# The last mixer and the last experts of a four-layer kernel, reordered

**Trace summary.** The page is one execution under the profiler, slowest core; times in us unless marked ns, Lnnn a source line. Parts: engine busy times, 40 slices in busy tenths (PEclk is TensorE's granted clock), DMA queues, the critical chain, the costliest instruction groups (busy, mean ns, idle before and its releaser), DMA issues. The chain is left out here.

```text
span 417.0 us, 7452 instructions; the slowest of 8 cores (410.0 to 417.0 us)
## 1 busy us (share of the span) xinstructions
PE 308.4 (74%) x2936; PEld 204.4 (49%) x2936; DVE 200.6 (48%) x616; ACT 165.5 (40%) x316; POOL 18.1 (4%) x33
## 2 busy tenths in 40 slices
PE   0349868876858878996877868768493998676693
PEld 0237744544526446995644445443173775552242
DVE  1447983324155434213543445436755557814553
ACT  3345431543432347553234633223254642022462
POOL 2001210000000003000000000000020001200100
PEclk9978976798998998998899898998895899955655
DMA  7999960000000000000000000000000000000000
GB/s 198 318 335 334 351 232 0 2 0 2 2 0 2 2 0 2 0 2 0 2 2 0 2 1 2 0 2 0 1 3 2 2 2 2 3 2 0 3 0 13
DMA packets 2162, 19.00 MB, mean 46 GB/s; under 512 B 208, under 2 KB 848, under 8 KB 1232
## 3 DMA queue, kind: packets, MB, share of 16 engines
q1 hardware_dynamic: 2128, 18.53, 13.6%
HBM read 18.40 MB, written 0.13 MB: 44 GB/s over the span
## 5 line engine op out<-in xcount | busy, mean ns | idle before, releaser
L262 PE MATMUL PS<-masks 128*128 128x512 bf16 x136 | 44.6, 463 | 11.7 <-PEq L102 9.5
L131 ACT ACT_TABLE_LOAD x29 | 37.2, 1283 | 20.0 <-PEq L102 19.4
L1047 ACT ACTIVATE big<-PS 128x1536 f32<-128x1536 f32 (+1 forms) x20 | 26.4, 1324 | 40.4 <-PE PS L972 40.4
L947 PE MATMUL PS<-masks 128*128 128x256 bf16 (+1 forms) x128 | 22.1, 298 | 11.4 <-DVE qk L1061 6.2
L262 PEld LDWEIGHTS PS<-masks 128*128 128x128 bf16 x136 | 14.6, 115 | 30.5 <-issue 22.4
L410 PE MATMUL PS<-w_l_mixer,R 128*128 128x128 f32 x24 | 7.2, 367 | 29.0 <-DVE R L379 19.2
L1057 DVE TENSOR_REDUCE turned<-PS 128x4 f32<-128x512 f32 (+2 forms) x24 | 20.3, 887 | 12.2 <-PE PS L956 12.2
L410 PEld LDWEIGHTS PS<-w_l_mixer,R 128*128 128x128 f32 x24 | 3.6, 153 | 35.1 <-issue 19.4
L1037 DVE COPY tmps<-PS 128x256 f32<-128x256 f32 x14 | 6.0, 425 | 30.5 <-PE PS L982 30.5
L947 PEld LDWEIGHTS PS<-masks 128*128 128x128 bf16 x128 | 10.8, 101 | 20.0 <-DVE qk L1061 9.0
L1233 ACT ACTIVATE big<-PS,w_l_attend 128x256 f32<-128x256 f32 x32 | 13.7, 477 | 11.3 <-PE PS L1201 11.3
(11 more groups left out here) (340 smaller groups left out, 601.8 us busy)
## 6 DMA issues: line engine op xcount, KB each, us to landing
w_l_up<-in_l_up SPq DMA_DIRECT2D x2, 2048.0 KB, 33.0
w_l_down<-in_l_down SPq DMA_DIRECT2D x2, 2048.0 KB, 38.2
w_l_experts<-in_l_experts SPq DMA_DIRECT2D x1, 3038.0 KB, 15.3
w_l<-in_l SPq DMA_DIRECT2D x1, 2993.5 KB, 52.1
w_l_attend<-in_l_attend SPq DMA_DIRECT2D x1, 1724.0 KB, 21.5
w_l_mixer<-in_l_mixer SPq DMA_DIRECT2D x1, 864.0 KB, 45.2
w_l_mixer<-in_l_mixer SPq DMA_DIRECT2D x1, 529.0 KB, 16.8
w_l_mixer<-in_l_mixer SPq DMA_DIRECT2D x1, 323.5 KB, 6.0
```

The costliest lines, as they stand in the source:

```text
L131: act.activation(net.scratch[:, net.tables:net.tables + 1], net.w["eps"][:, 0:1], func)
L262: pe.matmul(self.PS[:, bank, :], self.ident_bf[:], self.masks[:, 0:512].bitcast(BF16), start=True, stop=True)
L947: pe.matmul(at, net.ident_bf[:], bc(mask.unsqueeze(1), [P, 2, n]), start=True, stop=False, skip_group_check=True)
L1047: act.activation(ex[g % 2][:, :, 0:cols], PS[:, base:base + 4, 0:cols], ACT.Exp, scale=scale).then_inc(exp_ready, 1)
```

**Timings so far.**

| what | value |
|---|---|
| median of 3 runs (lowest, highest) | 417.63 us (417.27, 419.92) |
| the profiled execution's own time | 418.81 us |
| span of its slowest core, of all cores | 417.0 us, 410.0 to 417.0 us |
| PE busy over the span | 308.4 us (74%) |
| DVE, ACT, POOL busy | 200.6 (48%), 165.5 (40%), 18.1 us (4%) |
| granted TensorE clock, mean of the slowest core | 0.860 |
| 310 to 412 us: start of the pairs to the end of the experts | PE busy 77.7, DVE 54.9, ACT 37.8 us |

**Task.**

```python
# mixer (8 heads, head width 16, 64 slots), per token t of a sequence of 256
q, k, v = silu(x @ Wq), silu(x @ Wk), x @ Wv
f = sigmoid(x @ Wf1 @ Wf2)              # decay of each slot;  s = 1 - f
hk = hk * f_t + k_t (outer) s_t;  ok_t = q_t . hk        # first recurrence
qv = softmax(ok)                                          # over the 64 slots
hv = hv * f_t + s_t (outer) v_t;  ov_t = qv_t . hv        # second recurrence
out = rmsnorm(ov * sigmoid(x @ Wg1 @ Wg2)) @ Wo
# experts: top 2 of 8 by sigmoid scores, hidden width 176, weights in bf16
y = sum over chosen e of (relu((x * score_e) @ up_e) ** 2) @ down_e
out = y + (relu(x @ shared_up) ** 2) @ shared_down        # float32
```

**Modification.** In the mixer: keys are projected first and the pairs of levels 0 to 3 start as soon as four of the seven packed key copies are there; the value projections move from `l3proj` and `l3tree` into the softmax; 1 - f is computed by a second sigmoid with scale -1, and copied by GpSimd; `cross(0)` moves ahead of `turn(1)`, and PSUM is zeroed behind `cross(1)` in bf16; `grow(l + 1)` stands ahead of `weigh(l)`; the second recurrence takes the levels in the order 0, 1, 6, 2, 7, 3, 4, 5, so that the two unmasked levels, evicted by ScalarE, lie between masked ones, evicted by VectorE, with two PSUM sets in place of three; its first two levels read the softmax from PSUM. The norm behind `l3wo` reads PSUM. In the experts: two experts form a pair; the token weights are spread over partitions by matmuls with a broadcast stationary operand and multiplied with the transposed input, in place of scaling and transposing rows for each expert; relu, square and eviction handle a pair at a time; the shared up projection comes ahead of the routing; the sum over experts is made by matmuls with the identity in PSUM. The core of the diff:

```diff
-            pe.matmul(PS[0:16, 4, 0:TOK], w["L3a_wf1"][:], net.UT[:], start=True, stop=True).then_inc(narrow, 1)
-            pe.matmul(PS[0:16, 5, 0:TOK], w["L3a_wg1"][:], net.UT[:], start=True, stop=True).then_inc(narrow, 1)
-            for n, (name, g, dst) in enumerate(sides):
+            for n, (name, g) in enumerate((("L3a_wk", 0), ("L3a_wk", 1), ("L3a_wq", 0), ("L3a_wq", 1))):
                 pe.matmul(PS[:, n, 0:TOK], w[name][:, g, :], net.UT[:], start=True, stop=True).then_inc(projected, 1)
+            pe.matmul(PS[0:16, 6, 0:TOK], w["L3a_wf1"][:], net.UT[:], start=True, stop=True).then_inc(narrow, 1)
+            pe.matmul(PS[0:16, 7, 0:TOK], w["L3a_wg1"][:], net.UT[:], start=True, stop=True).then_inc(narrow, 1)
+            net.keep_warm(pe, WARM_WIDE, bank=5)
+            pe.wait_ge(copied, 1)
             for i in range(2):
-                pe.wait_ge(copied, i + 1)
...
-            for l in range(LEVELS):
-                if l < LAST:
-                    pe.wait_ge(u_copied, l + 1)
-                u = net.UT[:, 0:P] if l == LAST else u_even[l]
-                ins = pe.matmul(PS[:, 6 + l // 4, l % 4 * P:(l % 4 + 1) * P], u, w["L3a_wv"][:], start=True, stop=True)
-                if l % 4 == 3:
-                    ins.then_inc(v_ready, 1)
+            pe.wait_ge(copied, 2)
+            for t in range(NT):
+                ins = pe.matmul(PS[:, 6, t * P:(t + 1) * P], net.g_g1[:, t * P:(t + 1) * P], w["L3a_wg2"][:], start=True, stop=True)
+            ins.then_inc(gate_lin, 1)
...
-            for n, (name, g, dst) in enumerate(sides):
-                act.wait_ge(projected, n + 1)
-                act.activation(dst[:, g, :], PS[:, n, 0:TOK], ACT.Silu).then_inc(taken, 1)
+            for i, dst in enumerate((k_rows, q_rows)):
+                act.wait_ge(projected, 2 * (i + 1))
+                act.activation(dst, PS[:, 2 * i:2 * i + 2, 0:TOK], ACT.Silu).then_inc(taken, 1)
             for i in range(2):
                 act.wait_ge(wide, i + 1)
                 act.activation(prefix[:, tile(i)], PS[:, 4 + i, :], ACT.Sigmoid).then_inc(decay_ready, 1)
+            act.activation(source_all, flat(PS[:, 4:6, :]), ACT.Sigmoid, scale=-1.0).then_inc(s_ready, 1)
+            act.wait_ge(gate_lin, 1)
+            act.activation(net.U[:], PS[:, 6, 0:TOK].rearrange("p (t d) -> p t d", t=NT), ACT.Sigmoid).then_inc(gate_ready, 1)
...
-            pool.memset(nil, 0.0).then_inc(cleared, 1)
+            pool.memset(kept[1][:, 0:TOK], 0.0).then_inc(cleared, 1)
+            pool.wait_ge(s_ready, 1)
+            pool.tensor_copy(suffix, source_all).then_inc(suffixed, 1)
...
+            dve.wait_ge(narrow, 1)
+            dve.tensor_copy(net.g_f1, PS[0:16, 6, 0:TOK]).then_inc(copied, 1)
+            dve.wait_ge(taken, 1)
+            for l in range(4):
                 dve.tensor_copy(packed(k_even[:, l * TOK:(l + 1) * TOK], l), even(k_flat, l)).then_inc(k_copied, 1)
-            dve.wait_ge(v_ready, 1)
-            dve.tensor_copy(v_flat[:, 0:HALF], PS[:, 6, :]).then_inc(v_taken, 1)
-            dve.wait_ge(decay_ready, 2)
-            for dst in (suffix, source_all):
-                dve.tensor_scalar(dst, prefix, -1.0, 1.0, ALU.mult, ALU.add).then_inc(s_ready, 1)
+            dve.wait_ge(narrow, 2)
+            dve.tensor_copy(net.g_g1, PS[0:16, 7, 0:TOK]).then_inc(copied, 1)
+            for l in range(4, LAST):
+                dve.tensor_copy(packed(k_even[:, l * TOK:(l + 1) * TOK], l), even(k_flat, l)).then_inc(k_copied, 1)
+            dve.wait_ge(taken, 2)
             dve.tensor_tensor(qk_rows, q_rows, k_rows, ALU.mult).then_inc(multiplied, 1)
-            dve.wait_ge(v_ready, 2)
-            dve.tensor_copy(v_flat[:, HALF:FULL], PS[:, 7, :]).then_inc(v_taken, 1)
...
+            pe.wait_ge(k_copied, 4)
+            pe.wait_ge(taken, 2)
+            pairs(range(4), 0).then_inc(low_ready, 1)
             pe.wait_ge(k_copied, LAST)
-            pairs(range(4), 0).then_inc(low_ready, 1)
-            pe.wait_ge(v_taken, 1)
-            for t in range(NT):
-                pe.matmul(PS[:, 6, t * P:(t + 1) * P], net.UT[:, t * P:(t + 1) * P], w["L3a_wv"][:], start=True, stop=True)
-                ins = pe.matmul(PS[:, 6, TOK + t * P:TOK + (t + 1) * P], net.g_g1[:, t * P:(t + 1) * P], w["L3a_wg2"][:], start=True, stop=True)
-            ins.then_inc(gate_lin, 1)
+            pe.wait_ge(s_ready, 1)
+            pe.wait_ge(gate_ready, 1)
+            pairs(range(4, LAST), 4).then_inc(high_ready, 1)
             pe.wait_ge(low_masked, 1)
             for g in range(2):
                 for j in range(4):
                     rows = slice(32 * j, 32 * j + 32)
                     ins = pe.matmul(PS[:, j, g * P:(g + 1) * P], k_rows[rows, g, 0:P], q_rows[rows, g, P:TOK], start=True, stop=True, skip_group_check=True)
             ins.then_inc(last_ready, 1)
-            pe.wait_ge(decay_ready, 2)
-            pe.wait_ge(v_taken, 2)
-            pe.wait_ge(gate_ready, 1)
-            pe.wait_ge(rest_taken, 1)
-            pairs(range(4, LAST), 4).then_inc(high_ready, 1)
+            pe.wait_ge(high_taken, 1)
             pe.wait_ge(high_masked, 1)
-            pe.wait_ge(high_taken, 1)
             turn(0)
             pe.wait_ge(multiplied, 1)
             for hp in range(HP):
                 ins = pe.matmul(PS[:, 6 + hp // 2, hp % 2 * TOK:(hp % 2 + 1) * TOK], w["L3a_spread"][:, hp % 2, :], qk_rows[:, hp // 2, :],
                                 start=True, stop=True, skip_group_check=True)
             ins.then_inc(spread, 1)
-            turn(1)
             pe.wait_ge(last_taken, 1)
             cross(0)
-            pe.wait_ge(cleared, 1)
-            pe.wait_ge(started, 1)
-            for t in range(NT):
-                pe.matmul(PS[:, 6 + t, :], w["ident"][:], nil, start=True, stop=False, skip_group_check=True)
+            turn(1)
             for l in range(1, LEVELS):
                 if l + 1 < LEVELS:
                     turn(l + 1)
                 cross(l)
+                if l == 1:
+                    pe.wait_ge(cleared, 1)
+                    pe.wait_ge(started, 1)
+                    for t in range(NT):
+                        pe.matmul(PS[:, 6 + t, :], net.ident_bf[:], nil, start=True, stop=False, skip_group_check=True)
                 add(l - 1)
             add(LAST)
 
...
                 r = 1 << l
-                dve.wait_ge(p_saved, l + 1)
+                p_even, p_odd, q_even = even(prefix, l), odd(prefix, l), even(suffix, l)
                 if l == 0:
-                    dve.wait_ge(s_ready, 2)
-                ends, starts = even(prefix, l)[:, :, r - 1:r], packed(prefixes[l], l)[:, :, r - 1:r]
-                p_odd, q_even = odd(prefix, l), even(suffix, l)
+                    dve.wait_ge(suffixed, 1)
+                ends, starts = p_even[:, :, r - 1:r], p_odd[:, :, r - 1:r]
                 if l == LAST - 1:
                     p_odd, ends, q_even, starts = p_odd[:, 1::2], ends[:, 1::2], q_even[:, 0::2], starts[:, 0::2]
                 shape = list(p_odd.shape)
-                dve.tensor_tensor(p_odd, p_odd, bc(ends, shape), ALU.mult).then_inc(p_mul, 1)
                 dve.wait_ge(q_saved, l + 1)
                 dve.tensor_tensor(q_even, q_even, bc(starts, shape), ALU.mult).then_inc(q_mul, 1)
+                dve.wait_ge(p_saved, l + 1)
+                dve.wait_ge(q_mul, l + 1)
+                dve.tensor_tensor(p_odd, p_odd, bc(ends, shape), ALU.mult).then_inc(p_mul, 1)
                 dve.wait_ge(p_mul, l + 1)
-                dve.wait_ge(q_mul, l + 1)
 
             def weigh(l):
                 dve.wait_ge(crossed, l + 1)
                 if l >= 2:
                     dve.wait_ge(added, l - 1)
                 if l == LAST:
-                    dve.wait_ge(p_mul, LAST)
                     dve.tensor_tensor(weighted[l % 2].rearrange("p (s c) -> p s c", s=HP), PS[:, 2 * (l % 2), :].rearrange("p (s c) -> p s c", s=HP),
                                       of_tile(prefix, 1), ALU.mult).then_inc(weighed, 1)
                 else:
...
                 for hp in range(HP):
                     ins = pe.transpose(PS[:, t, hp * P:(hp + 1) * P], acc[:, hp * TOK + t * P:hp * TOK + (t + 1) * P], w["ident"][:])
                 ins.then_inc(turned, 1)
-            net.keep_warm(pe, WARM_SOFT, bank=3)
+            for l in range(LEVELS):
+                if l < LAST:
+                    pe.wait_ge(u_copied, l + 1)
+                u = net.UT[:, 0:P] if l == LAST else u_even[l]
+                ins = pe.matmul(PS[:, 2 + l // 4, l % 4 * P:(l % 4 + 1) * P], u, w["L3a_wv"][:], start=True, stop=True)
+                if l % 4 == 3:
+                    ins.then_inc(v_ready, 1)
+            for t in range(NT):
+                ins = pe.matmul(PS[:, 6, t * P:(t + 1) * P], net.UT[:, t * P:(t + 1) * P], w["L3a_wv"][:], start=True, stop=True)
+            ins.then_inc(rest_lin, 1)
+            net.keep_warm(pe, WARM_SOFT, bank=7)
...
 
         @block.vector
         def _(dve):
```

(165 more changed lines are left out.)

295 lines of the change are left out of this document (130 added, 165 removed).

**Forecast.** It took TensorE to pace the mixer's levels and the experts, at half clock there. From 417.6 us it took about 11 us for the mixer and added 2 for the experts: about 408.5 us, range 398 to 417.

**Effect.** The kernel now needs 3.8% less time.

The kernel after took 403.29 us, the median of 4 runs (401.99 to 412.36), beside 418.77 us for the one before (417.27 to 434.13) on the same chips. The ratio is 0.962, with a 95% interval of 0.956 to 0.968: about 16 us less.

What follows compares the result with a forecast made beforehand.

Steps and rivals of the forecast that it cites:

- The early start, 8 to 9 us: Last mixer: cross(0) comes 8 to 9 us earlier, with early pairs, growth behind the masks and the values gone.
- The value projections, named as a reason as well: Last mixer: value projections hold engines ahead of the first cross products, though nothing needs them before the softmax; no separate size.
- as soon as four key copies are ready: Last mixer: pairs issued once four key copies are ready, part of the 8 to 9 us for cross(0).
- The levels behind it would take what they took: Last mixer: levels behind cross(0) were paced by TensorE and should take the same time.
- The feared way to the other side: Clock stays half through experts and tree; tree bound by VectorE and ScalarE; about 421 us; slower by over 1%: 0.11.
- 2 us from the second recurrence: Last mixer: direct PSUM reads and unmasked levels between masked ones give 2 us.
- 0.5 us from the copy ahead of the norm: Last mixer: the copy gone ahead of the norm gives 0.5 us.
- 2 us more in the experts: Last experts: TensorE's added work, partly helped by a higher clock, counted as 2 us more.
- 29.3 us for TensorE: Last experts: TensorE's summed matmuls and adds at half clock, 7 us more than the stage took.
- the hope of a higher clock: Last experts: denser work may lift the clock for part of the stage, so only 2 us more is counted.
- the 16 us that it gives: Last experts: TensorE's need at full clock, about 16 us, 6 less than the stage took.
- off the path: Last experts: the old shared up projection, 2.2 us, is gone but was not on the path.

**Why the prediction was right in its direction, and where its sum was wrong.**

**The main cause.** The kernel became about 16 us faster, and nearly two thirds of it is that the first cross products of the last mixer start 9.6 us sooner after the first pairs, 9.0 us in place of 18.6 us. What brought them forward is mainly the order: VectorE masks as soon as pairs are there, with the growth of the decays behind the masks, and TensorE computes all pairs in one burst. With this order put back, and all else as changed, the distance was 15.7 us in all cores, 6.7 us more. About 0.7 us of that is a wait for an eviction by ScalarE that the kernel before did not have, so some 6.0 of the 9.6 us are the order's (0.6 of them by way of the clock, which was lower over the matmuls ahead of the cross products). Another 2.1 us are the gate and the last value products, which before stood between the first pairs and the first mask: ScalarE evicted them ahead of its save of the decays, and VectorE's growth waited for that save (first pairs to first mask 5.9 us before, 3.8 us with the order put back). About 1.5 us come from the cross products no longer standing behind the transposition of the next level. These two are read from rows and were not put back alone. The changed mixer with the old experts took 0.960 of the time (0.947 to 0.974) and had 13.3 of the 14.9 us that the last layer lost.

**The early start, 8 to 9 us: right in its mechanism, a little small.** From the ready input to the first cross products the medians of the stages fell by 0.8 + 9.6 us. The value projections, named as a reason as well, count twice: the eight level products, put back ahead of the pairs, delayed these by 2.0 us and gave 0.6 us back in the softmax, and the products behind the first pairs are part of the 2.1 us above. The first pairs still came only 0.8 us sooner, as with the level products put back they came 7.9 us after the input, where the kernel before took 6.7 us: the other edits there cost 1.2 us. The step "as soon as four key copies are ready" did nothing: all seven copies were done 1.2 us ahead of the first pairs in every core, which followed TensorE's own decay and gate matmuls.

**The levels behind it would take what they took: nearly.** They took 1.1 us more in the median, and 2.6 us more in two cores (21.0 us) with a granted clock of 0.92 over them. The feared way to the other side, a tree bound by VectorE and ScalarE because the growth runs only one level ahead, did happen, once. This row of the kernel after is the transposition for level 2, and it waits 1.55 us for ScalarE's save of the decays:

```profile
319.19 0.66 PE L1529 MATMUL PS<-w_l_mixer,w_l_down 128*128 128x128 f32 x4 [1.55 <-ACT w_l_down L1605]
```

From the cross products of level 2 on, a level takes 2.12 us in both kernels (322.50, 324.62, 326.75 us and so on after; 332.85, 334.97, 337.09 us before). The growth is one save late at the start of the tree and never again.

**2 us from the second recurrence: right.** It gave 1.8 us, and the softmax, whose result is now read from PSUM, 0.4 us. With the levels put back in their order, 1.1 us of this was lost; the rest was not separated. The median hides what the slowest core gained: before, three cores, the slowest among them, took 17.8 to 18.7 us for the recurrence, with the clock at 0.50 over its last 7 us, and the others 14.4 to 15.1 us; after, the clock stayed at 1.00 and no core took more than 13.9 us. The forecast had no term for that, and why the clock fell sooner in those three was not tested.

**0.5 us from the copy ahead of the norm: too small.** The output gave 1.4 us. The copy is 0.5 of it. Another 0.8 us lie between the start of the transposes of the output and the first use of them on VectorE, 1.59 us in every core before and 0.76 to 0.82 us in six cores after (1.22 us in the other two). The granted clock was 0.50 to 0.53 over the whole output before, and 0.54 to 0.76 after, where it fell 0.6 to 3.8 us into it. Why was not tested.

**2 us more in the experts: wrong in sign, and the step that failed is the price of a matmul.** The forecast priced 32 down matmuls at 0.22 us and 16 spreads at 0.72 us, from rows of before at half clock, got 29.3 us for TensorE, 7 us more than the stage took, and set that down to a loss of 2 us in the hope of a higher clock. (At full clock 29.3 us would be 14.7 us and not the 16 us that it gives; nothing else hung on that.) The stage fell from 22.8 to 20.5 us. The hope came true: the clock, 0.50 all through the stage before, rose to 1.00 after 13.8 to 14.1 us in five cores, which took 20.4 us, and after 18.4 to 18.8 us in three, which took 22.0 us. But even the three late cores took less than the 22.8 us of before, and the reason is the price. Both prices came from matmuls whose stationary operands had 128 and 48 rows in turn. In the change a pair of experts shares 112 rows, and the down matmuls follow at 0.105 us; the spread has 128 rows every time and takes 0.52 us. That is 3.7 and 3.2 us less, so TensorE's sum at half clock is about 22.4 us, without waits, and the cores at half clock almost to the end measured 22.0 us. The shape alone was shown to do this: with the old experts one by one, padded from 48 to 112 rows and columns and nothing else changed, the down matmuls went from 0.22 to 0.105 us and the stage from 22.79 to 20.47 us, at a clock of 0.50 to its end. So pairing experts, spreading weights and adding in PSUM brought less together than the zeros alone: they needed the higher clock to come to the same 20.4 us.

**Not in the sum: the routing, +0.65 us.** The shared up projection ahead of the routing was booked as free. It brings GpSimd's squares beside VectorE's last gate instructions, and these take 0.3 to 0.8 us longer in all 8 cores (below). With the changed experts alone the routing grew by the same 0.66 us, with the changed mixer alone it did not (8.73 us). The old shared up projection, which the forecast called off the path, was on it: TensorE spent the first 2.2 us of the old experts' stage on it and began the first transposes only at 391.40 us, though VectorE had scaled their inputs by 390.07 us. The sum did not use this.

So the gain was forecast as 9 us and came out as about 16: the mixer gave 12.9 us by the medians of its stages where 11 were booked, and the experts 2.3 us where a loss of 2 was booked. The direction and most of the mixer's sum were understood; that the result lay within the range in spite of the experts owes something to its width of 19 us.

**What to carry to other kernels.**

When several engines wait for one first result, look at what each has in its queue ahead of that result's chain: work needed only later cost some 6 us here by its place. When one order is put back to see what it is worth, compare each wait with the kernel before, since the changed kernel can add a wait that was never there. Take the price of a matmul from a row with the same shapes before and after it, by the distance from start to start; where 128 rows alternate with fewer, padding the smaller stationary operand with zeros may be the cheapest change of all. Where the clock and the slowest core vary, cut every core at the same events, compare medians of distances, and set beside each the granted clock of the same stretch: 1.5 of the 2.3 us in the experts were clock.

**What the hardware showed that was not expected.**

**Stationary operands of 128 and 48 rows in turn.** All of these are bf16 at a granted clock of 0.50 (1.2 GHz). Down matmuls (128 moving columns) with 128 and 112 rows in turn follow at 0.105 us, with 128 and 48 rows at 0.22 us; up matmuls of 256 moving columns with 128 and 112 stationary columns follow at 0.215 us, with 128 and 48 (or 64) at 0.33 us. The difference is 0.11 us each time, of the size of one weight load of the trace (0.10 to 0.15 us). The weight loads (PEld) show where it comes from. First the old experts padded to 112 rows, core 5:

```profile
392.33 0.31 PE L1970 MATMUL PS<-dnB_bf,big 112*128 112x128 bf16 x1
392.34 0.15 PEld L1969 LDWEIGHTS PS<-dnA_bf,big 128*128 128x128 bf16 x1
392.44 0.31 PE L1969 MATMUL PS<-dnA_bf,big 128*128 128x128 bf16 x1
```

Then the kernel before, core 5:

```profile
397.37 0.31 PE L1968 MATMUL PS<-dnA_bf,big 128*128 128x128 bf16 x1
397.61 0.10 PEld L1969 LDWEIGHTS PS<-dnB_bf,big 48*128 48x128 bf16 x1 [0.20 <-issue]
397.61 0.28 PE L1969 MATMUL PS<-dnB_bf,big 48*128 48x128 bf16 x1
```

Padded, the load of the next weights starts within 0.01 us of the matmul before it and runs under it. With 48 rows it starts 0.24 us behind that matmul's start, together with its own matmul. Why the shape decides this, no run shows. The Trainium skill, "TensorE: Matmul & The Clock Gate", section "The mechanism", says that a weight load overlaps matmuls in flight only when their groups of 32 rows differ, and ahead of that names loads into a background weight buffer as another case. By the groups alone these traces do not agree: 128 and 112 rows take the same four groups, and the load runs under the matmul; 48 rows take two of the four, and it does not.

**VectorE and GpSimd on SBUF at once.** The last gate instructions of VectorE in the kernel after, where the shared projection's squares on GpSimd have moved beside them, in core 0 and in core 1. First core 0, where the squares come behind the first four:

```profile
369.37 0.64 DVE L599 SCALAR_TENSOR_TENSOR gate<-w_l_experts,gate 128x8 f32<-128x8 f32 x4
369.95 0.61 POOL L2047 TENSOR_TENSOR big<-big 128x256 f32<-128x256 f32 x1 [23.70 <-ACT big L2025]
370.05 0.55 DVE L602 TENSOR_TENSOR cw<-gate 128x16 f32<-128x16 f32 x1
```

Then core 1, where both squares overlap them:

```profile
371.27 0.61 POOL L2047 TENSOR_TENSOR big<-big 128x256 f32<-128x256 f32 x1 [22.14 <-ACT big L2025]
371.45 1.30 DVE L599 SCALAR_TENSOR_TENSOR gate<-w_l_experts,gate 128x8 f32<-128x8 f32 x4
371.84 0.60 POOL L2048 TENSOR_TENSOR big<-big 48x256 f32<-48x256 f32 x1
```

They take 1.30 us in place of 0.64 us. One by one, the first two take 0.46 and 0.65 us, where one by itself takes 0.22 us, and each ends within 0.03 us of the end of a square. In core 0 it is the next instruction (L602) that is caught: 0.55 us in place of the 0.18 us that it takes in core 1 and in the kernel before. The Trainium skill, "SBUF — State Buffer", section "SBUF: two separate sides", calls the port pair that GpSimd shares with VectorE's instructions of two SBUF inputs an exclusive lock, where the loser blocks for the whole instruction; this trace agrees.
